# Routing's choice, weights and positions for two groups of tokens at once

**Trace summary.** The page is one execution under the profiler, slowest core; times in us unless marked ns, Lnnn a source line. Parts: engine busy times, 40 slices in busy tenths (PEclk is TensorE's granted clock), DMA queues, the critical chain, the costliest instruction groups (busy, mean ns, idle before and its releaser), DMA issues.

```text
span 867.9 us, 36706 instructions
## 1 busy us (share of the span) xinstructions
PE 744.9 (86%) x14417; PEld 596.2 (69%) x14417; DVE 655.2 (75%) x1684; ACT 580.2 (67%) x1164; POOL 560.6 (65%) x755
## 2 busy tenths in 40 slices
PE   5778888988888998998978776789889999999993
PEld 4456666766666766766756554578779999987872
DVE  2246788889889879889988887648657777788773
ACT  3576887879888878877977554434326666666651
POOL 6366456778878868878876666624805666666563
PEclk9799999999999989999999897799999999999997
DMA  8321022122202202202220200500023333368673
GB/s 230 79 52 48 6 52 52 32 64 65 70 22 71 67 22 70 65 25 67 66 74 22 61 24 24 171 14 10 32 53 87 93 90 92 95 191 229 165 218 112
DMA packets 78148, 66.91 MB, mean 77 GB/s; under 512 B 8975, under 2 KB 68248, under 8 KB 77984
## 3 DMA queue, kind: packets, MB, share of 16 engines
q1 hardware_dynamic: 68512, 47.14, 21.0%
q0 software_dynamic: 8416, 16.93, 5.9%
q10 hardware_dynamic: 1056, 0.52, 0.2%
HBM read 42.46 MB, written 22.56 MB: 75 GB/s over the span
## 4 chain that ended last, share of the span: by engine, by line
PE 33%; DVE 31%; issue 15%; POOL 8%; ACT 8%; DMA 2%; SPq 2%; POOLq 0%; DVEq 0%; ACTq 0%
POOL mixed L1417 7%; DVE mx L1522 5%; PE bank L513 4%; PE pair_x L689 4%; PE bank L706 3%; DVE Ex L1526 3%; PE pair_x L774 3%; PE pair_x L898 3%; PE pair_y L774 2%; PE pair_x L599 2%; DVE rot L1454 2%; ACT Am L1004 2%; PE bank L786 2%; DVE c_hit L1619 2%; PE bank L916 2%
## 5 line engine op out<-in xcount | busy, mean ns | idle before, releaser
L1417 POOL DMA_INDIRECT mixed<-f_y,f_x x135 | 131.4, 973 | 94.8 <-issue 62.6
L1300 POOL DMA_INDIRECT routed<-c_row,c_idx x128 | 137.3, 1073 | 83.9 <-PE bank L706 42.9
L916 PEld LDWEIGHTS bank<-Qblk,Am 128*128 128x128 f32 x540 | 79.0, 190 | 18.7 <-issue 9.1
L1185 ACT ACTIVATE qk<-pair_x 128x256 f32<-128x256 f32 x135 | 52.2, 386 | 58.8 <-PE pair_x L898 58.8
L916 PE MATMUL bank<-Qblk,Am 128*128 x540 | 83.7, 278 | 2.6 <-issue 1.3
L689 PE MATMUL pair_x<-con,Ex 128*128 128x128 f32 x512 | 74.4, 293 | 11.7 <-ACT Am L1004 9.0
L1039 ACT COPY ExT<-pair_x 128x1024 f32<-128x1024 f32 x64 | 64.6, 1009 | 29.6 <-PE pair_x L689 29.3
L1522 DVE TENSOR_REDUCE mx<-pair_y 128x16 f32<-128x1024 f32 x64 | 77.2, 1206 | 6.0 <-PE pair_y L599 6.0
L1526 DVE TENSOR_TENSOR Ex<-pair_y,mx 128x1024 f32<-128x1024 f32 x64 | 78.4, 1224 | 2.2
L1004 ACT ACTIVATE Am<-pair_x 128x1024 f32<-128x1024 f32 x64 | 65.0, 1015 | 21.6 <-PE pair_x L599 21.5
L599 PE MATMUL pair_y<-Kblk,KQ 32*64 32x256 f32 x1024 | 76.8, 412 | 1.2 <-issue 1.2
(11 more groups left out here) (215 smaller groups left out, 2048.2 us busy)
## 6 DMA issues: line engine op xcount, KB each, us to landing
f_x<-routed SPq DMA_DIRECT2D x135, 65.0 KB, 2.0
ctxD<-in_ctx SPq DMA_DIRECT2D x32, 256.0 KB
ctxP<-in_ctx SPq DMA_DIRECT2D x16, 256.0 KB
maskB<-in_mask_BxS_if SPq DMA_DIRECT2D x16, 256.0 KB
Cblk<-mixed SPq DMA_DIRECT2D x8, 512.0 KB, 4.2
Kblk<-mixed SPq DMA_DIRECT2D x8, 512.0 KB
block_out<-X SPq DMA_DIRECT2D x14, 256.0 KB
mixed<-f_y,f_x POOLq DMA_INDIRECT x135, 2.4
```

Of the source, the lines that this page charges most:

```text
L916: ins = pe.matmul(banks[F_O[n % 2]][:, 0:D], f_hT[:, u % 3, c * P:(c + 1) * P], wdn[:, bass.ds(e, 1), c, :].rearrange("p o d -> p (o d)"), ...
L1300: pool.indirect_dma_start(routed[:, :], bass.IndirectOffsetOnAxis(ap=c_idx[:, d % ROW_SLOTS, t, n:n + 1], axis=0), c_row[:, d % ROW_SLOTS, ...
L1417: pool.indirect_dma_start(mixed[:, :], bass.IndirectOffsetOnAxis(ap=f_x[:, u, D + 1:D + 2].bitcast(I32), axis=0), f_y[:, u, :], None, boun ...
```

**Starting point.**

- time, median of 3 runs: 863.02 us (856.88 to 866.0)
- the profiled execution's own time: 869.75 us
- its span: 867.9 us
- PE (TensorE matmul) busy: 744.9 us, 86%
- PEld (TensorE weight load) busy: 596.2 us, 69%
- DVE (VectorE) busy: 655.2 us, 75%, 1,684 instructions
- ACT (ScalarE) busy: 580.2 us, 67%, 1,164 instructions
- POOL (GpSimd) busy: 560.6 us, 65%, 755 instructions
- chain that ended last, by engine: PE 33%, DVE 31%, issue 15%, POOL 8%, ACT 8%

**Reference program.**

```python
logits = xn @ gate_w.T
probs = jax.nn.softmax(logits, axis=-1)
tk_probs, tk_idx = jax.lax.top_k(probs, TOP_K)
tk_probs = tk_probs / (jnp.sum(tk_probs, axis=-1, keepdims=True) + EPS)
onehot = tk_idx[..., None] == jnp.arange(NUM_EXPERTS)[None, None, :]
w = jnp.sum(tk_probs[..., None] * onehot.astype(tk_probs.dtype), axis=1)
out = _swiglu(xf, sWg, sWu, sWd)
for e in range(NUM_EXPERTS):
    out = out + w[:, e:e + 1] * _swiglu(xf, Wg[e], Wu[e], Wd[e])
```

**Modification.**

`PAIRED` groups (the first 14) are routed two at a time, in every second step; groups 14 and 15 stay single. In a step whose group d is even and under 14, VectorE only scales the logits of one group. In the next step it works out choice, weights and positions of both groups with tiles twice as long. ScalarE takes one exponential over [128, 8, 8] in place of eight of [128, 8], from logits that VectorE has shifted by their minimum (one more VectorE operation). The equality test of the first choice and the multiplication by the order are one operation. Positions are added in PSUM, in place, where a tile in SBUF held them; TensorE's counts take one matmul per tile in place of up to two. The linear attention's `a_k_T` in TensorE waits for the product that reads these positions, where it waited for the base before it. Scattering stays at eight transfers a step, one step later for the first group of a pair; group 13 has all its eight in step 18. The rows of a group wait in one of four buffers, where there were three, and the lists of the table of tiles share room with an attention buffer, which is done by then.

```diff
+PAIRED = 14
+BT = 2 * GT
+def batch_of(g):
+    if g < PAIRED:
+        return (g - 1, g) if g % 2 else ()
+    return (g,)
+def batch_number(g):
+    return g // 2 if g < PAIRED else PAIRED // 2 + g - PAIRED
+BATCHES = batch_number(GROUPS - 1) + 1
+def first_sent(s):
+    d = s - BEHIND
+    return d - 1 if 1 <= d <= PAIRED - 1 else d if PAIRED <= d < GROUPS - 1 else None
+def rest_sent(s):
+    return first_sent(s - 1)
...
-C_STEPS = 19
+C_STEPS = 18
 X_FIRST = 4 * GT
-ROW_SLOTS = 3
+ROW_SLOTS = 4
 B_LOADS = 4
...
-        c_sel = sb("c_sel", [P, GT, E], BF16)
-        c_m = sb("c_m", [P, GT])
-        c_best = sb("c_best", [P, TOP + 1, GT])
-        c_pos = sb("c_pos", [P, GT, E])
-        c_hit = sb("c_hit", [P, TOP + 1, GT, E])
+        c_p = sb("c_p", [P, BT, E])
+        c_q = sb("c_q", [P, BT, E])
+        c_t = sb("c_t", [P, BT, E])
+        c_min = sb("c_min", [P, TOP, BT])
+        c_pick = sb("c_pick", [P, TOP, BT, E])
+        c_sel = sb("c_sel", [P, BT, E], BF16)
+        c_m = sb("c_m", [P, BT])
+        c_best = sb("c_best", [P, TOP + 1, BT])
+        c_hit = sb("c_hit", [P, TOP + 1, BT, E])
         c_e = c_hit[:, TOP]
...
             def a_k_T(f, h, d):
                 pe.wait_ge(S["a_r1"], f + 1)
                 pe.wait_ge(S["a_r2"], 2 * f + 2)
-                if on(d):
-                    pe.wait_ge(S["c_read"], d + 1)
+                if on(d) and batch_of(d):
+                    pe.wait_ge(S["c_read"], 2 * batch_number(d) + 2)
                 elif on(h):
...
                 if on(f):
                     pe.wait_ge(S["a_ph"], 2 * f + 2)
                 elif on(d):
-                    pe.wait_ge(S["c_read"], d + 1)
+                    pe.wait_ge(S["c_read"], 2 * batch_number(d) + 2 if batch_of(d) else 2 * batch_number(d))
                 pe.wait_ge(S["c_xfTd"], c + 1)
                 for t in range(GT):
                     ins = pe.matmul(banks[FRONT0][:, t * E:(t + 1) * E], xfT[:, c * GN + t * P:c * GN + (t + 1) * P], gateT[:, :],
@@ -731,20 +769,17 @@
             def c_positions(d, h):
-                pe.wait_ge(S["c_seld"], d + 1)
+                tiles = len(batch_of(d)) * GT
+                pe.wait_ge(S["c_seld"], batch_number(d) + 1)
                 if on(h):
                     pe.wait_ge(S["a_yTd"], h + 1)
                 bank = banks[FRONT0]
-                pe.matmul(bank[:, 0:GT * E], before[:, :], c_sel[:, :, :].rearrange("p t e -> p (t e)"),
+                pe.matmul(bank[:, 0:tiles * E], before[:, :], c_sel[:, 0:tiles, :].rearrange("p t e -> p (t e)"),
                           start=True, stop=False, skip_group_check=True)
-                for t in range(GT - 1):
-                    later = GT - 1 - t
-                    pe.matmul(bank[:, (t + 1) * E:GT * E], ones[:, :],
-                              c_sel[:, t:t + 1, :].to_broadcast([P, later, E]), start=False, stop=False,
-                              skip_group_check=True)
-                for t in range(GT):
-                    ins = pe.matmul(bank[:, GT * E:(GT + 1) * E], ones[:, :], c_sel[:, t, :], start=False,
-                                    stop=(t == GT - 1), skip_group_check=True)
+                for t in range(tiles):
+                    ins = pe.matmul(bank[:, (t + 1) * E:(tiles + 1) * E], ones[:, :],
+                                    c_sel[:, t:t + 1, :].to_broadcast([P, tiles - t, E]), start=False,
+                                    stop=(t == tiles - 1), skip_group_check=True)
                 ins.then_inc(S["c_ps"], 1)
...
             def c_exp(c):
-                act.wait_ge(S["c_ch"], C_STEPS * c + 3)
-                for t in range(GT):
-                    act.activation(c_e[:, t, :], c_p[:, t, :], ACT.Exp, scale=-1.0, bias=c_min[:, 0, t:t + 1]).then_inc(S["c_ex"], 1)
+                n = len(batch_of(c)) * GT
+                act.wait_ge(S["c_ch"], C_STEPS * batch_number(c) + 3)
+                act.activation(c_e[:, 0:n, :], c_q[:, 0:n, :], ACT.Exp, scale=-1.0).then_inc(S["c_ex"], 1)
...
             def c_scatter(d, par, k):
                 if k == 0:
-                    pool.wait_ge(S["c_idxd"], d + 1)
+                    n = batch_number(d | 1 if d < PAIRED else d)
+                    pool.wait_ge(S["c_idxd"], n + 1)
                     pool.wait_ge(S["c_put"], d + 1)
-                    pool.wait_ge(S["c_ch"], C_STEPS * d + C_STEPS)
+                    pool.wait_ge(S["c_ch"], C_STEPS * n + C_STEPS)
                     if since(d, 1):
...
-                if not s_is_last(s) and on(d):
+                if sent == PAIRED - 2:
+                    for k in range(GT * TOP):
+                        c_scatter(sent + 1, odd, k)
+                if first is not None:
                     values_of_a(a, 2)
-                    c_scatter(d, par, 0)
+                    c_scatter(first, par, 0)
                 if on(f):
...
-            def per_token(v):
-                return v.rearrange("p (t o) -> p t o", o=1).to_broadcast([P, GT, E])
-            def per_expert(v):
-                return v.rearrange("p (o e) -> p o e", o=1).to_broadcast([P, GT, E])
+            def per_token(v, n):
+                return v[:, 0:n].rearrange("p (t o) -> p t o", o=1).to_broadcast([P, n, E])
+            def per_expert(v, n):
+                return v.rearrange("p (o e) -> p o e", o=1).to_broadcast([P, n, E])
             def c_chain(c):
                 def chain(ins, n):
                     ins.then_inc(S["c_ch"], 1)
-                    dve.wait_ge(S["c_ch"], C_STEPS * c + n)
-                return chain
-            hit = c_hit[:, 0, :, :]
+                    dve.wait_ge(S["c_ch"], C_STEPS * batch_number(c) + n)
+                return len(batch_of(c)) * GT, chain
             def c_softmax(c):
-                chain = c_chain(c)
+                at = GT * (len(batch_of(c | 1)) - 1) * (c % 2) if c < PAIRED else 0
                 dve.wait_ge(S["c_rsd2"], c + 1)
                 dve.wait_ge(S["c_lg_ps"], c + 1)
                 logits = banks[FRONT0][:, 0:GT * E].rearrange("p (t e) -> p t e", e=E)
-                chain(dve.tensor_tensor(c_p[:, :, :], logits, per_token(c_rs2[:, :]), ALU.mult), 1)
-                chain(dve.tensor_tensor(c_p[:, :, :], per_expert(gate_sum[:, :]), c_p[:, :, :], ALU.subtract), 2)
-                chain(dve.tensor_reduce(c_min[:, 0, :], c_p[:, :, :], AX, ALU.min), 3)
-            def c_pick_of(src, n, chain, at):
-                chain(dve.tensor_tensor(hit, src, per_token(c_min[:, n, :]), ALU.is_equal), at)
-                chain(dve.tensor_tensor(hit, hit, per_expert(order), ALU.mult), at + 1)
-                chain(dve.tensor_reduce(c_m[:, :], hit, AX, ALU.max), at + 2)
-                chain(dve.tensor_tensor(c_pick[:, n, :, :], per_expert(order), per_token(c_m[:, :]), ALU.is_equal), at + 3)
+                dve.tensor_tensor(c_p[:, at:at + GT, :], logits, per_token(c_rs2[:, :], GT), ALU.mult).then_inc(S["c_lgd"], 1)
+                if batch_of(c):
+                    n, chain = c_chain(c)
+                    p, q = c_p[:, 0:n, :], c_q[:, 0:n, :]
+                    dve.wait_ge(S["c_lgd"], c + 1)
+                    chain(dve.tensor_tensor(p, per_expert(gate_sum[:, :], n), p, ALU.subtract), 1)
+                    chain(dve.tensor_reduce(c_min[:, 0, 0:n], p, AX, ALU.min), 2)
+                    chain(dve.tensor_tensor(q, p, per_token(c_min[:, 0, :], n), ALU.subtract), 3)
             def c_first(d):
-                chain = c_chain(d)
-                c_pick_of(c_p[:, :, :], 0, chain, 4)
-                chain(dve.scalar_tensor_tensor(c_t[:, :, :], c_pick[:, 0, :, :], TAKEN, c_p[:, :, :], ALU.mult, ALU.add), 8)
+                n, chain = c_chain(d)
+                q, hit, pick = c_q[:, 0:n, :], c_hit[:, 0, 0:n, :], c_pick[:, 0, 0:n, :]
+                chain(dve.scalar_tensor_tensor(hit, q, 0.0, per_expert(order, n), ALU.is_equal, ALU.mult), 4)
+                chain(dve.tensor_reduce(c_m[:, 0:n], hit, AX, ALU.max), 5)
+                chain(dve.tensor_tensor(pick, per_expert(order, n), per_token(c_m[:, :], n), ALU.is_equal), 6)
+                chain(dve.scalar_tensor_tensor(c_t[:, 0:n, :], pick, TAKEN, q, ALU.mult, ALU.add), 7)
             def c_second(d):
-                chain = c_chain(d)
-                chain(dve.tensor_reduce(c_min[:, 1, :], c_t[:, :, :], AX, ALU.min), 9)
-                c_pick_of(c_t[:, :, :], 1, chain, 10)
-                dve.tensor_tensor(c_sel[:, :, :], c_pick[:, 0, :, :], c_pick[:, 1, :, :], ALU.add).then_inc(S["c_seld"], 1)
-            def c_weights(d, par):
-                chain = c_chain(d)
-                dve.wait_ge(S["c_ex"], GT * d + GT)
-                dve.wait_ge(S["c_idxd"], min(d + 1, GROUPS - 1))
-                chain(dve.tensor_tensor(c_hit[:, 0:TOP, :, :], c_pick[:, :, :, :],
-                                        c_e[:, :, :].rearrange("p (o t) e -> p o t e", o=1).to_broadcast([P, TOP, GT, E]),
-                                        ALU.mult), 14)
```

(115 more changed lines are left out.)

26 lines of the change are left out of this document (11 added, 15 removed).

**Estimate beforehand.** It took the steps as bound by VectorE's in-order list, with TensorE's 28.13 us close behind as floor. 15.4 us from light steps + 3 from heavy ones - 2 for scatters and lists = 16 us, so 847 us, range 836 to 861.

**Effect.** New time over old: 0.9853, so faster.

The changed kernel takes 851.14 us (median of 20 runs, 848.21 to 858.05); the kernel before took 869.05 us in the same rounds (856.88 to 879.23). The ratio is 0.9853 with a 95% interval of 0.9825 to 0.9881: the change makes the kernel 1.5% faster. Ratios here are of fast runs alone, and ten of the twenty runs of the kernel before were slow ones, over 1.5% above its fastest, so that 0.9853 (864.7 against 852.0 us on average) isn't the quotient of the two medians, 0.979. Beside later kernels, on other occasions, the same changed kernel gave 0.9826 (0.9788 to 0.9864) and 0.9796 (0.976 to 0.9832), so 13 to 18 us.

What follows compares the result with a forecast made beforehand.

Steps and rivals of the forecast that it cites:

- One of its terms: Steps that route two groups: each a net 0.5 us shorter, 3 us gained in all.
- one gain: Seven steps without routing: 2.2 us gained in each, 15.4 us in all.
- The main cause: VectorE's in-order list: second choice, index and weights, 5.36 us together, go from the path in seven steps.
- A light step: Step without routing: TensorE's 28.13 us is the floor, at most 3.45 us to be had, 2.2 expected.
- Only part of the time taken off VectorE is gained: Steps without routing: of 5.36 us off VectorE's path, 2.2 expected, since two engines taking turns never close up fully.
- The first choice counts for nothing: First choice in VectorE's list: VectorE has slack there while TensorE leads, so no gain was counted.
- The product of choice and positions stalls: VectorE in two-group steps: 1.7 us less stall against 1 us longer operations, net 0.5 us each, 3 us.
- The later scatters and the lists: Later scatters and table of lists: 2 us given back.
- The strongest way to the other side: Two-group steps wait 2 us more, steps without routing win 0.5: 874 us; slower by over 1% got 0.08.

**Why the prediction was right.**

The prediction was 847 us, 1.9% below the 863.02 us measured then; measured was 1.5%, and 851.14 us lies in its range of 836 to 861. The cause it named is the cause. One of its terms had the wrong sign, one gain was larger than it looked for, and the two errors nearly cancel: that the sum came so close is in part luck.

- **The main cause: routing done every second step takes 5.4 us off VectorE's list in seven steps.** Shown. With everything but the pairing the kernel took 873.12 us beside 867.62 of the kernel before, so all of the gain, and 0.7% more, is the pairing. In a step without routing VectorE is busy 21.2 us where it was 27.5, and at full granted clock the step takes 28.1 us where it took 30.4. With one exponential per tile put back it kept its gain (ratio 0.9772), and with the positions put back into SBUF also (0.9811).
- **A light step, one without routing, can't fall below TensorE's 28.13 us, and gives 2.2 us, since TensorE follows close behind.** The size was right, the reason was not. At full granted clock one light step took 28.11 us where the step took 30.43, 2.3 us less; over all such steps it was 1.2 to 2.5. But the 28.13 us were TensorE's busy time in a step at clock 0.95; in a light step at 1.00 TensorE is busy only 25.61 of 28.11 us, and that the step took just the floor's length is chance. What follows close behind VectorE is mostly GpSimd: in five of the seven light steps the chain stays in its in-order list, 20.2 of 27.89 us in one of them, and in the other two it goes through TensorE. That is read from the profile's chain; no kernel with less work on GpSimd was run.
- **Only part of the time taken off VectorE is gained.** Shown. With the weights' arithmetic left out of the kernel before, some 29 us off VectorE's list were worth 13.4 us, 0.46 for one, and the chain through such a step had gone over to GpSimd (22.6 of 29.34 us).
- **The first choice counts for nothing, since VectorE has slack there.** Borne out: with one exponential alone put into the kernel before, a stall added 1.5 us of VectorE's time at that place in seven steps, and at the same granted clock the step took 31.54 us beside 31.57.
- **Late light steps give more than 2.2 us.** This was missed. Step 14 went from 32.2 to 25.9 us and step 16 from 25.8 to 21.5. Their heavy partners take some of it back (step 17: 26.9 to 30.2), so the last two pairs, steps 14 to 17, give 7.1 us, and the first five together 6.1. The late steps have less attention work, and VectorE stood long behind GpSimd in two of them: in the kernel before the rotary product `rot` took 4.8 us in step 14, where 1.2 is usual, and the second choice's `c_hit` 2.83 us in step 16, where 0.19 is. In the changed kernel `rot` took 2.1 us at most, and step 16 has no second choice. A similar stall of the second choice in step 15, a heavy one, stayed (`c_pick`, 3.6 us in both kernels). That these stalls are the reason is argued from the profiles; steps 14 and 16 also ran at a granted clock of 0.95 and 0.93 before and 1.00 after. With twelve groups paired in place of fourteen, which takes the pair of steps 16 and 17 away and brings GpSimd's eight extra scatters into step 17, the kernel took 858.23 us beside 850.26; by an estimate from the two profiles 2.3 us of that are the pair and 3.7 the scatters.
- **The product of choice and positions stalls, and 1.7 us of it go when a source lies in PSUM; against 1 us of longer operations that makes each heavy step, one that routes two groups, 0.5 us shorter, 3 us in all.** The step that failed. The instruction did fall, from 1.96 to 0.21 us with that edit alone, but the kernel took 867.83 beside 867.62 us: the next product of choice, the one for the weights, also of two SBUF sources, rose from 0.68 to 2.41 us. So a heavy step at full clock is 0.3 to 1.0 us longer (31.45 against 30.44), and the seven together took 9.2 us in the profile, 6.6 of them in steps 5 and 17, at a granted clock of 0.90 and 0.66. Even free of the stall it would not be shorter: with the weights moved behind the divisions their product took 0.29 us, and the step 30.55.
- **The later scatters and the lists cost 2 us.** Neither seen nor excluded. Steps 17 and 18 together went from 66.0 to 65.2 us in these profiles, with the eight extra scatters that GpSimd sends at the end of pairing in step 18, where GpSimd was busy only 14.43 of 39 us and then 22.30. But two other profiles without pairing had 58.7 and 62.3 us there, and two more of the changed kernel 64.8 and 66.7. Where they fall on a busier step it costs more, by an estimate 3 to 4 us: with eight groups paired, step 13 took 35.61 us in place of 30.28 (part of it by a granted clock of 0.90), and the whole kernel 868.46 beside 866.92.
- **The strongest way to the other side, 874 us: the heavy step 2 us longer, the light one only 0.5 shorter.** Its first half came true in part (0.3 to 1.0 us at full clock) and its second didn't (1.2 to 2.5 us and more).

Over all, 7 × 2.2 = 15.4 us for light steps was too low by 7 us (22.4 in the profiles), and the heavy steps took 9.2 where they were to give 3. Step 18 adds 4.0 and the stretch ahead of step 4 adds 3.3 to the 21.2 us between the two spans; step 18 varies by as much without pairing (39.0 us here, 35.3 in the profile of the kernel with the positions in PSUM alone), and medians differ by less than these two profiles. The forecast's 16 us is nearer to the measured 13 to 18 than its terms are to theirs. Both sums hold steps at lower clock, so they are good to a few us.

Open: why the other edits, without pairing, cost 0.7%. The positions in PSUM alone cost nothing (1.0004), one exponential alone neither (0.9966). At full clock the steps of that kernel are as long as before (30.3 to 30.5 us), and more of them ran at a lower granted clock.

**What to carry to other kernels.**

When a chain of small instructions costs almost the same for a tile twice as long (here 0.22 us for 128x64, 0.19 for 128x32), do it for two pieces at once every second step: the count of instructions, and of occasions to stall, halves, and only every second step pays. Price a microsecond off one engine's list by leaving such work out of the kernel once: here it was worth 0.46 us at the weights, while time added at the first choice cost nothing. Then ask the chain, and not the busy shares, which engine comes next: here it was GpSimd, in light steps of 28.11 us busy 24.16, less than TensorE and ScalarE. And never book a stall as gone because one instruction has lost it; look whether the next one of the same kind has taken it.

**What the runs showed of the hardware.**

- A VectorE operation with both sources in SBUF that meets GpSimd's work of 128x512 ends with it, and not with one instruction but with the whole run of them that follows closely: 0.28 us of work took 2.32 us across two blocks, 0.19 us of work took 3.57 us across a run of three. This is the second case, in the kernel before, first VectorE, then GpSimd (start us, us):

```profile
480.18 3.57 DVE c_pick L1579
```

```profile
480.64 1.05 POOL L1249 TENSOR_TENSOR Kblk<-ctxT,con 128x512 f32<-128x512 f32 x1
481.64 1.05 POOL L1249 TENSOR_TENSOR Qblk<-qT,con 128x512 f32<-128x512 f32 x1
482.64 1.04 POOL L1249 TENSOR_TENSOR Kblk<-ctxT,con 128x512 f32<-128x512 f32 x1
```

  The run ends at 483.68 and `c_pick` at 483.75. It had begun 0.46 us ahead of the first block, more than its own work takes, while a scatter of GpSimd was under way; whether the scatter holds it too isn't shown. The product of choice and positions with one source in PSUM never took over 0.214 us in 16 steps, at the place where it took 1.96. The page "SBUF — State Buffer" of the Trainium skill, section "Who interferes with whom", says that a VectorE instruction with two SBUF inputs contends with a GpSimd instruction that reads SBUF, and that one with at most one SBUF input doesn't, outside the modes that use both ports; the trace agrees in both, with these numbers.
- TensorE's granted clock was 0.85 to 0.95 in two to ten of the steps 4 to 14 of every profile (a part of the step at 1.2 GHz), mostly after steps in which it was busy 26.5 to 27.9 of 30.4 to 31.5 us at 2.4 GHz. Such a step took 1 to 2.5 us longer than its like at 1.00 (32.7 against 30.4). Which steps, changed from profile to profile. A gain of 1 us a step can drown in that: with the weights later in the list a heavy step at full clock was 0.9 us shorter, and the kernel 851.93 us beside 853.04, which can't be told from no change.
